# The mixer rewritten, the softmax phases' front and tail reordered, linear attention in 64-token chunks

**Profiler page.** The page is one execution under the profiler, slowest core; times in us unless marked ns, Lnnn a source line. Parts: engine busy times, 40 slices in busy tenths (PEclk is TensorE's granted clock), DMA queues, the critical chain, the costliest instruction groups (busy, mean ns, idle before and its releaser), DMA issues. The chain is left out here.

```text
span 342.1 us, 6409 instructions; the slowest of 8 cores (340.1 to 342.1 us)
## 1 busy us (share of the span) xinstructions
PE 292.0 (85%) x2514; PEld 160.0 (47%) x2514; DVE 218.4 (64%) x496; ACT 207.1 (61%) x365; POOL 104.4 (31%) x150
## 2 busy tenths in 40 slices
PE   0668445899999998899995999789999997899995
PEld 0532323433233243577783887333232334377775
DVE  3787966479888114786565646468889504497655
ACT  1048200468898933999862211357889862899891
POOL 1582213968887003122122032501101001112211
PEclk9999655999999999999997659999999999999999
DMA  4438500000000000000000000000000000000001
GB/s 92 91 73 239 189 0 3 0 1 3 0 2 2 0 2 0 2 1 2 2 3 0 2 0 2 2 0 0 2 2 1 2 2 1 0 2 2 0 3 33
DMA packets 11949, 6.50 MB, mean 19 GB/s; under 512 B 3176, under 2 KB 10896, under 8 KB 11920
## 3 DMA queue, kind: packets, MB, share of 16 engines
q1 hardware_dynamic: 11920, 6.10, 7.1%
HBM read 5.83 MB, written 0.26 MB: 18 GB/s over the span
## 5 line engine op out<-in xcount | busy, mean ns | idle before, releaser
L998 DVE TENSOR_REDUCE s_mx<-s_raw 128x2 f32<-128x1024 f32 x64 | 75.5, 1220 | 14.2 <-PE s_raw L1163 13.9
L1078 ACT ACTIVATE s_prob<-s_low 128x512 f32<-128x512 f32 x128 | 67.3, 603 | 6.4 <-PE s_low L1196 5.9
L1366 DVE TENSOR_TENSOR e_h_lo<-e_h_full,e_h_hi 128x512 bf16<-128x512 f32 x48 | 32.7, 691 | 27.7 <-ACT e_h_full L1469 27.7
L1462 ACT ACTIVATE e_h_hi<-e_hid,m_b 128x512 bf16<-128x512 f32 x64 | 47.5, 742 | 3.9 <-PE e_hid L1488 2.5
L1469 ACT ACTIVATE e_h_full<-e_hid,m_b 128x512 f32<-128x512 f32 x64 | 47.5, 743 | 0.0
L1502 PE MATMUL e_yps<-m_w_hi,e_h_hi 128*128 128x128 bf16 x232 | 41.5, 219 | 1.0 <-POOL e_h_lo L1547 1.0
L1504 PE MATMUL e_yps<-m_w_hi,e_h_lo 128*128 128x128 bf16 x232 | 41.5, 219 | 0.0
L1503 PE MATMUL e_yps<-m_w_lo,e_h_hi 128*128 128x128 bf16 x232 | 41.5, 219 | 0.0
L1196 PE MATMUL s_low<-s_q,s_k 32*128 32x512 bf16 x128 | 38.7, 380 | 2.4 <-ACT s_q L1068 2.4
L1547 POOL TENSOR_TENSOR e_h_lo<-e_h_full,e_h_hi 128x512 bf16<-128x512 f32 x16 | 18.6, 1160 | 70.1 <-ACT e_h_full L1469 70.1
L1210 PE MATMUL s_av<-s_prob,m_v_wide 128*32 128x256 f32 x512 | 39.2, 389 | 0.8 <-ACT s_av_s L1083 0.6
(11 more groups left out here) (337 smaller groups left out, 530.8 us busy)
## 6 DMA issues: line engine op xcount, KB each, us to landing
w_raw<-in_L_ffn_W SPq DMA_DIRECT2D x16, 256.0 KB, 6.4
m_x<-in_L_attn_x SPq DMA_DIRECT2D x1, 256.0 KB, 3.0
mx_phases<-in_L_attn_pos_phases SPq DMA_DIRECT2D x1, 256.0 KB, 6.2
out_x<-m_x SPq DMA_DIRECT2D x1, 256.0 KB, 2.3
m_w_g<-in_L_attn_Wg SPq DMA_DIRECT2D x1, 128.0 KB, 3.5
mx_w_raw<-in_L_ffn_weight SPq DMA_DIRECT2D x1, 64.0 KB, 2.6
m_ffn_bias<-in_L_ffn_bias SPq DMA_DIRECT2D x1, 64.0 KB, 5.9
m_w_pv<-in_L_attn_Wpv SPq DMA_DIRECT2D x1, 64.0 KB, 3.3
```

What stands on the lines that cost most here:

```text
L998: dve.tensor_reduce(mx[:, i, h:h + 2], raw[raw_turn(m) % 2][:, :, :], AX.X, ALU.max, negate=True)\
L1078: act.activation(prob[:, prob_slot(g, i) + first + place, :], low[low_turn(m, place) % 3][:, :], ACT.Exp)\
L1366: dve.tensor_tensor(h_lo[:, e % SETS, c, :], h_full[:, c, :], h_hi[:, e % SETS, c, :], ALU.subtract)\
L1462: act.activation(h_hi[:, e % SETS, c, :], hid[n % 4][:, :], ACT.Gelu_apprx_tanh, bias=m.b1[:, e, c:c + 1])
```

**Old kernel.**

| what | before |
|---|---|
| device time, median of 3 runs | 344.87 us (344.52 to 345.66) |
| the profiled execution's own time | 344.16 us |
| its span, slowest core | 342.1 us |
| busy PE / DVE / ACT / POOL | 292.0 / 218.4 / 207.1 / 104.4 us |
| mean granted TensorE clock, by core | 0.934 to 0.943 |
| mixer, 0 to 58.5 us | PE 30.0, DVE 40.1, ACT 17.0 us busy |
| first softmax phase and experts | 58.5 to about 181 us |
| linear attention | about 181 to 215.8 us |
| second softmax phase | 215.8 to 293.6 us |
| second experts | 293.6 to 342.1 us |

**Task.**

```python
x = L0_attn_x
x = x + 0.5 * _L0_ffn_ref(_layernorm(x, axis=-1), ...)    # ternary weight from mean |W|
x = x + _L0_attn_ref(_layernorm(x, axis=-1), ...)         # cos/sin tables, gates, cumsum over tokens
x = x + 0.5 * _L0_ffn_ref(_layernorm(x, axis=-1), ...)
x = x + 0.5 * _L1_ffn_ref(_layernorm(x, axis=-1), ...)    # softmax attention + 8 experts, top 2
x = x + _L1_attn_ref(_layernorm(x, axis=-1), ...)         # linear attention
x = x + 0.5 * _L1_ffn_ref(_layernorm(x, axis=-1), ...)
# _L1_attn_ref
W = jnp.cumsum(jnp.einsum('blhd,blhe->blhde', K, V), axis=1)
out = jnp.einsum('blhd,blhde->blhe', Q, W).reshape(B, L, D)
# _L1_ffn_ref
scores = jnp.einsum('bqhd,bkhd->bhqk', q, k) / jnp.sqrt(jnp.float32(Dh))
attn = jax.nn.softmax(scores, axis=-1)
x = x + ctx @ Wo
h1 = jax.nn.gelu(jnp.einsum('td,edf->etf', xt, W1) + b1[:, None, :])
ye = jnp.einsum('etf,efd->etd', h1, W2) + b2[:, None, :]
```

**Change tried.** In the mixer the residual rows and the bias rows go into the accumulation banks by matmuls, instead of by operations of VectorE and GpSimd; the norm reads the banks. The ternary weight is made of two comparisons behind the transpose, with its load ahead of the others, and the bias comes as one row. The cosine and sine parts are added by accumulating two sets of transposes; the running sum of the gate is made by matmuls with a causal matrix. Token groups are turned and copied in halves. `keep_busy` matmuls write banks that nobody reads. In the softmax phases the order of the front is written out, the table of exponentials is loaded at its start and that of GELU in the tail; the last group of values is turned, divided and projected in halves, and the residual goes in by a matmul. The first expert's low parts are all made by VectorE. Linear attention scores and masks each tile in two chunks of 64 tokens, with another state for the second chunk, and two output banks.

The diff, cut to its core; first the mixer, then softmax and experts, then linear attention.

```diff
-            def add_ffn(k, done, i):
-                dve.wait_ge(biased[k].sem, biased[k].at())
-                dve.wait_ge(ffn_ps[k].sem, ffn_ps[k].at(i + 1))
-                dve.scalar_tensor_tensor(out=m.x[:, i, :], in0=bank[i][:, 0:D], scalar=0.5,
-                                         in1=base[:, i, :], op0=ALU.mult, op1=ALU.add).then_inc(done.sem, 1)
...
+            def threshold():
 
                 dve.wait_ge(tern_loaded.sem, tern_loaded.at())
-                dve.tensor_scalar(m.half_bias[:, :], m.ffn_bias[:, :], 0.5, None, ALU.mult).then_inc(half_bias_done.sem, 1)
+                dve.tensor_scalar(half_alpha[:, 0:1], alpha[:, :], 0.5, None, ALU.mult).then_inc(alpha_done.sem, 1)
+                dve.tensor_scalar(half_alpha[:, 1:2], alpha[:, :], -0.5, None, ALU.mult).then_inc(alpha_done.sem, 1)
                 dve.wait_ge(mean_ps.sem, mean_ps.at())
-                dve.tensor_copy(delta[:, 0:1], small_bank[:, 0:1]).then_inc(delta_done.sem, 1)
-                dve.wait_ge(delta_done.sem, delta_done.at(1))
-                dve.tensor_scalar(delta[:, 1:2], delta[:, 0:1], -1.0, None, ALU.mult).then_inc(delta_done.sem, 1)
-                dve.tensor_scalar(w_pos[:, :], w_raw[:, :], delta[:, 0:1], None, ALU.is_gt).then_inc(over_done.sem, 1)
+                dve.tensor_copy(delta[:, :], small_bank[:, 0:1]).then_inc(delta_done.sem, 1)
+
+            def ternary_parts():
+
+                dve.wait_ge(weff_ps.sem, weff_ps.at())
                 dve.wait_ge(delta_done.sem, delta_done.at())
-                dve.tensor_scalar(w_neg[:, :], w_raw[:, :], delta[:, 1:2], None, ALU.is_lt).then_inc(over_done.sem, 1)
+                dve.wait_ge(alpha_done.sem, alpha_done.at())
+                dve.tensor_scalar(w_pos[:, :], w_bank[:, 0:P], delta[:, 0:1], half_alpha[:, 0:1],
+                                  ALU.is_gt, ALU.mult).then_inc(over_done.sem, 1)
+                dve.tensor_scalar(w_neg[:, :], w_bank[:, 0:P], -1.0, delta[:, 0:1],
+                                  ALU.mult, ALU.is_gt).then_inc(over_done.sem, 1)
+
+            def ternary_sum():
+
                 dve.wait_ge(over_done.sem, over_done.at())
...
+            norm_stats("a", row_tile)
+            threshold()
+            norm_apply("a", row_tile, z, (0, 1))
+            ternary_parts()
+            norm_apply("a", row_tile, z, (2, 3))
+            ternary_sum()
...
-            def position_retrieval():
-                dve.wait_ge(pv_done.sem, pv_done.at())
-                dve.wait_ge(tables.sem, tables.at())
-                dve.tensor_tensor(cos_in[:, :], pv[:, :], m.pos_cos[:, :], ALU.mult).then_inc(pos_in.sem, 1)
-                dve.tensor_tensor(sin_in[:, :], pv[:, :], m.pos_sin[:, :], ALU.mult).then_inc(pos_in.sem, 1)
+            def position_memory():
+                dve.wait_ge(mixer_loaded.sem, mixer_loaded.at())
+                dve.wait_ge(pv_ps.sem, pv_ps.at())
+                for n, (dst, table) in enumerate(((cos_in, m.pos_cos), (sin_in, m.pos_sin))):
+                    dve.wait_ge(tables.sem, tables.at() if n == 0 else tables.at(1))
+                    dve.scalar_tensor_tensor(out=dst[:, :], in0=pv_bank[:, :], scalar=m.b_pv[:, 0:1], in1=table[:, :],
+                                             op0=ALU.add, op1=ALU.mult).then_inc(pos_in.sem, 1)
+                dve.wait_ge(zeros_done.sem, zeros_done.at())
...
-                dve.tensor_tensor_scan(gate_sums[:, :], ones_row[:, :], gate[0:1, :], 0.0, ALU.add, ALU.add)\
-                    .then_inc(gcum_done.sem, 1)
...
-                dve.tensor_tensor(key_c[:, :], cos_in[:, :], sin_in[:, :], ALU.add).then_inc(kvr_done.sem, 1)
...
-            norm_stats("c", m.x, x2_done, add_retrieval)
-            norm_apply("c", m.x, z)
-            for i in range(NT):
-                add_ffn("c", x3_done, i)
+            norm_stats("c", out_tile, out_ps)
+            norm_apply("c", out_tile, z, range(NT))
+            for c, pair in enumerate(PAIRS):
+                dve.tensor_copy(m.x[:, pair, :], tile3(out_bank[c][:, 0:HALF], 2)).then_inc(x2_done.sem, 1)
+            for c, pair in enumerate(PAIRS):
+                dve.wait_ge(x2_done.sem, x2_done.at(c + 1))
+                dve.wait_ge(ffn_ps["c"].sem, ffn_ps["c"].at(c + 1))
+                dve.tensor_tensor(m.x[:, pair, :], tile3(last_bank[c][:, 0:HALF], 2), m.x[:, pair, :], ALU.add)\
+                    .then_inc(x3_done.sem, 1)
...
+            def keep_busy(times, where):
+
+                for _ in range(times):
+                    pe.matmul(where[:, :], m.ident_bf[:, :],
+                              m.m_split[:, 0, :, :, :].rearrange("p t h c -> p (t h c)"), start=True, stop=True)
...
+            def add_rows(where, src):
+
+                pe.matmul(where[:, 0:HALF], m.ident[:, :], src.rearrange("p t d -> p (t d)"),
+                          start=True, stop=False, skip_group_check=True)
+
+            def add_bias(where, row, factor, opens=False):
+
+                for i in range(2):
+                    pe.matmul(where[:, i * D:(i + 1) * D], factor, row, start=opens and i == 0, stop=False,
+                              skip_group_check=True)
+
+            def tokens_by(w, k, where, done):
+
+                for c in range(2):
+                    pe.wait_ge(zt_done[k].sem, zt_done[k].at(c + 1))
+                    for i in range(2 * c, 2 * c + 2):
+                        last = pe.matmul(in_bank(where, i), m.u_t[:, 1 + i * P:1 + (i + 1) * P], w[:, :],
+                                         start=False, stop=True, skip_group_check=True)
+                    last.then_inc(done.sem, 1)
+
...
+            def turned_sum(out, first, second, ready, done):
+
+                for n, src in enumerate((first, second)):
+                    pe.wait_ge(ready.sem, ready.at(n + 1))
+                    for i in range(NT):
+                        last = pe.matmul(out[:, i * P:(i + 1) * P], src[:, i * P:(i + 1) * P], m.ident[:, :],
+                                         start=(n == 0 and i == 0), stop=(n == 1), skip_group_check=True)
+                last.then_inc(done.sem, 1)
+
+            turned_sum(pv_bank, cos_in, sin_in, pos_mul, pos_ret_ps)
+            pe.wait_ge(causal_done.sem, causal_done.at())
+            pe.wait_ge(gate_one_done.sem, gate_one_done.at())
...
-            tokens_by(m.w_eff, "c", ffn_ps["c"])
+            add_rows(out_bank[0], base[:, pair_of(0), :])
+            add_bias(out_bank[0], m.bo_row[:, :], one)
+            keep_busy(5, x_bank[1])
+            pe.wait_ge(scal_done.sem, scal_done.at())
+            add_rows(out_bank[1], base[:, pair_of(1), :])
+            add_bias(out_bank[1], m.bo_row[:, :], one)
+            keep_busy(2, x_bank[1])
+            turned_sum(turn_bank[0], key_in_s, key_in_c, key_mul, key_ret_ps)
+            pe.wait_ge(pw_done.sem, pw_done.at())
+            add_bias(last_bank[0], m.ffn_row[:, :], half, opens=True)
+            keep_busy(6, x_bank[1])
+            pe.wait_ge(bl_done.sem, bl_done.at())
+            add_bias(last_bank[1], m.ffn_row[:, :], half, opens=True)
+            turn("bl", z, x_bank, 0)
+            turn("bl", z, x_bank, 1)
+            tokens_by(m.w_o, "bl", out_bank, out_ps)
+            pe.wait_ge(lin_done.sem, lin_done.at())
+            keep_busy(6, w_bank)
+            turn("c", z, x_bank, 0)
+            turn("c", z, x_bank, 1)
+            tokens_by(m.w_eff, "c", last_bank, ffn_ps["c"])
...
```

```diff
-            divide(NG - 1)
-
-
-            dve.wait_ge(y_done.sem, y_done.at())
+                    g = TURN_AT.index(t)
+                    divide(g, raw[values_turn(g) % 2][:, 0, :], slice(0, NT), g + 1)
+            dve.wait_ge(av_part.sem, av_part.at())
+            dve.tensor_copy(av_s[:, HALF:S], last_av[1]).then_inc(avs_second.sem, 1)
             for c, pair in enumerate(PAIRS):
+                divide(NG - 1, last_turned[c], pair, NG + c)
+
+
+            for c, pair in enumerate(PAIRS):
+                dve.wait_ge(wo_ps.sem, wo_ps.at(c + 1))
                 for i in range(NT)[pair]:
-                    dve.wait_ge(wo_ps.sem, wo_ps.at(i + 1))
-                    dve.tensor_tensor(m.y[:, i, :], out_bank[i][:, 0:D], m.y[:, i, :], ALU.add)\
-                        .then_inc(y2_done.sem, 1)
...
+            act.activation(warm[:, 0:1], m.half_pi[:, :], ACT.Exp, scale=-1.0)
...
-            take_rows(0)
-            act.wait_ge(v_ps.sem, v_ps.at())
-            act.activation(m.v_wide[:, :, :, 0:DH], av[:, :].rearrange("p (t h d) -> p t h d", t=NT, d=DH), ACT.Copy)\
-                .then_inc(v_done.sem, 1)
-            for g in range(1, NG):
+            for g in range(NG):
                 take_rows(g)
 
-            act.activation(warm[:, :], m.half_pi[:, :], ACT.Exp, scale=-1.0)
             for t in range(STEPS + SHIFTED_LAG):
                 if t in COPY_AT:
                     take_values(COPY_AT.index(t))
...
                     exponentials(t - SHIFTED_LAG)
                 if t % PAIRS_IN_HALF == SHIFT_AT and t < STEPS:
```

(190 more changed lines are left out.)

564 lines of the change are left out of this document (297 added, 267 removed).

**Forecast.** The prediction took the kernel as a chain of phases whose gains add up as each phase's own path shortens. Terms of 12, 11, 1 and 8 us sum to 32, less 2 given back: 344.9 - 30 = 315 us, between 305 and 326.

**After the run.** Run time went down by 8.3%.

The changed kernel takes 316.54 us (median of 4 runs, 316.08 to 317.2) against 345.26 us before in the same comparison: 28.7 us less, a ratio of 0.9166 with a 95% interval of 0.9133 to 0.9199. Its profiled execution has a span of 314.5 us on the slowest core, against 342.1 us. In some executions of any of these kernels the cores of one die show a lower clock and the time is some per cent longer; all medians and ratios here are of the executions without that.

The account below looks back on a forecast made before the run.

Parts of the forecast that it names:

- Gains in single phases add up: Whole kernel: a chain of phases, so single gains add up as far as each phase's own path gets shorter.
- Mixer, 12 us forecast: Mixer: loads 3 us, projection 2.5 us, scan with sums and copies 3 us, residuals and tail halves 3.5 us.
- loads, to the statistics of the first residual: Mixer start: the first step needs only the weight, not the broadcast bias ScalarE awaited until 8.20 us; 3 us.
- from there to the position part (the projection read in its bank): Mixer: VectorE reads the projection in its bank instead of waiting 3.07 us for a copy; 2.5 us.
- tail, from the first blend: Mixer's tail: residuals by matmul and work in halves; 3.5 us.
- 3 us for the scan with two sums of 0.69 us and the small copies: Mixer: dropping the 1.21 us gate scan from VectorE's chain, with two sums and small copies, gains 3 us.
- Softmax fronts and tails, 11 us forecast for both phases: Both softmax phases: table loads off ScalarE's chain, reordered fronts 2.5 us each; table, halves and residual in tails 3 us each.
- Linear attention, 8 us forecast: Linear attention: half the masked area, more parallel tiles and fillers that hold the clock give 8 us.
- The experts, 1 us forecast: Experts: the first expert's low part gives 1 us in all.
- Fillers stand in front of real work and some gains will hide behind another engine, so I give back 2 us: Whole kernel: 2 us taken off the summed gain of 32 us for fillers and hidden gains.
- The other side, 352 us: Slower case, chance 0.03: costly small matmuls, low clock; linear attention and mixer add 15 us, tables and loads give 8.

**Why the prediction was right, and in which steps it was not.**

**Outcome.** The forecast was 315 us; the kernel takes 316.5 us and was 345.3. There is no single cause: four shortenings add up along one chain, mixer 9.5, softmax 10.2, linear attention 6.7, experts 1.2 us on the slowest core's trace. Part of it is one lever, TensorE's clock: with only the filler matmuls of the mixer and of linear attention left out the kernel took 327.18 us, so they carry 10.6 of the 28.7 us, 8.2 of them in linear attention. That the forecast was only 1.5 us off is in part luck: one of its terms was 6.4 us too large and others 4.1 us too small.

**"Gains in single phases add up."** Nearly: of a shorter stretch only 0.4 us were given back in the exponentials behind it, and the trace fell by 27.6 us as the device time did by 28.7. But parts put back cost somewhat more than they had given: the mixer of before alone costs 11.7 us, the softmax phases of before 13.3, linear attention of before 6.3, which is 31.3 us together, without the experts, and not 28.7. The intervals of these times are 1.1 to 1.7 us to either side, so the sum alone proves little; the traces show where a part of it comes from. A front behind the old mixer takes 17.68 us at a granted clock of 0.85 instead of 16.61. With the old softmax phases the untouched linear attention fell to a clock of 0.89 on the slowest core and took 30.64 us instead of 27.51. So TensorE's clock couples the phases. Loads play a part too: with the old mixer put back the slowest core had its bias 2.0 us later than in the kernel before.

**Mixer, 12 us forecast: too large, for one term that had the wrong sign.** On the slowest cores it gave 9.5 us, as the mean of eight cores 9.8.

| step | forecast | slowest cores | mean of 8 |
|---|---|---|---|
| loads, to the statistics of the first residual | 3 | 4.5 | 2.9 |
| from there to the position part (the projection read in its bank) | 2.5 | 3.7 | 3.7 |
| from there to the first blend of the retrieved parts (scan, sums, copies) | 3 | -3.4 | -1.2 |
| tail, from the first blend | 3.5 | 4.75 | 4.4 |

The loads were sized well: the slowest core of the kernel before began its weight at 8.20 us, the mean core at 6.80, and now it is 3.92 and 4.08. The second row also holds a norm and transposes in halves, so the 3.7 us are not the projection's alone. Of the tail's gain 3.4 us came without any filler.

The step that failed is "3 us for the scan with two sums of 0.69 us and the small copies". The stretch took 14.87 us before (28.03 to 42.90) and takes 18.26 us now (19.88 to 38.14). VectorE has 2.2 us less work in it, but idles 6.45 us where it idled 0.84: 2.08 us for the gate's columns, 3.19 us for the sums of the key parts, and three short waits. The forecast set nothing against the gain for the work that TensorE got in exchange: two sets of position sums, two sets of key sums (1.05 and 1.06 us), the gate's columns and its running sum, the residuals, the biases and the fillers. When VectorE's chain got shorter, TensorE and ScalarE behind it became the ones that end last.

Some 2 us of that loss go with the clock. Every core had its granted clock at 0.50 once in the mixer, for some 3 us. On the slowest core and one other this was from 28 to 31 us, and the two sets of position sums took 1.96 and 1.91 us; on the other six cores it came later, and they took 1.16 and 1.06. There the stretch is 15.6 to 17.2 us long, against 14.9 to 15.6 before, so the 3 us are missing there too. Moving the key sums ahead of the bias and two fillers cut the wait to 1.66 us and did nothing for the kernel (316.64 us), as the next fillers were then in the way.

**Softmax fronts and tails, 11 us forecast for both phases: right.** The fronts gave 2.8 and 2.5 us (2.5 forecast), the tails 2.7 and 2.9 (3 forecast), in all 10.9 us. What was not forecast is that the exponentials take 0.37 us longer in each phase, so the two phases give 10.2 us. With the old softmax phases back the fronts were 19.12 and the tails 14.06 us again. The single parts of a front or a tail were not run apart, so that the table load is a part of it is read from the timelines. The table loads are 1.28 us each in both kernels; in the tail the next activation starts 1.29 us after the load does (113.02 after 111.73). The Trainium skill, "ScalarE: Activation LUTs", section "What ACT_TABLE_LOAD costs", has 1283 ns for the load and 1380 ns more for a drain at a switch. The load agrees; a drain of that size is not in these rows, and the measurement decides.

**Linear attention, 8 us forecast: a little too large, 6.7 us.** The prediction named half the masked area, more parallel tiles and fillers that hold the clock, and gave them one price. The runs take them apart. Without fillers the chunked phase takes 35.71 us at a clock of 0.63, longer than the unchanged one, which took 33.35 us at 0.80 when put back alone. With twenty fillers the old units take 28.82 us where the clock holds. The fillers are worth 8.2 us in the new phase and 4.5 in the old, the chunks 1.3 us with the clock held and nothing without. These 1.3 us include another number and other places of fillers. In kernel time the old units with fillers are 4.2 us behind the changed kernel (320.73 us), as three of their cores lost the clock and none of the changed kernel's did.

TensorE shows two levels here: a granted clock of 0.50 at the end of the old mixer, where it was busy for 8.20 of 17.63 us, and 1.00 where fillers closed the gaps. The Trainium skill, "TensorE: Matmul & The Clock Gate", section "What's actually happening", says that an array that has been idle gets half its clock, 1.2 GHz, and a busy one 2.4 GHz. The traces of those two stretches agree. The busy time alone does not foretell it, though: in the changed kernel's mixer the clock of the slowest core fell to 0.50 at 28 us, while TensorE had been busy in full in every microsecond from 18 us on, and on most cores it fell at another place. What made it fall is not shown.

**The experts, 1 us forecast:** 0.55 and 0.67 us, right.

**"Fillers stand in front of real work and some gains will hide behind another engine, so I give back 2 us".** The terms summed to 32 us and the trace has 27.6, so 4.4 us had to be given back. The scan's term is 6.4 us short (3 us forecast, 3.4 us the other way), linear attention 1.3 us and the exponentials 0.75 us; loads, projection, tail and experts gave 4.1 us more than forecast. Fillers in front of real work are a small part of it: on the slowest core the order of one bias and two fillers made 1.5 us of a wait, and putting them behind the key sums won nothing.

**The other side, 352 us,** had small matmuls as dear as large ones and the clock down in spite of the fillers. The clock stayed up, at a mean of 0.995 on all cores. And the smaller matmuls are cheaper: at full clock a unit of scores takes 0.66 us in 8 instructions where it took 1.16 us in 16, and the masked product of a tile 0.86 us in 64 instructions where it took 1.08 us in 32. Even with the clock down the chunked phase took 35.71 us, 1.5 us more than before, so the 15 us set against the change were too many.

**What to carry to other kernels.**

Where handovers leave TensorE idle, read the granted clock of the stretch before redesigning its work: the redesign of linear attention was worth 1.3 us with the clock held and cost time without, and the fillers in it were worth 8.2 us. Read it on all cores: the slowest one counts, and a dip costs 2 us at one place and half a microsecond at another. Work that is taken from one engine has a price on the one that gets it, and belongs in the sum. A chain made shorter on one engine hands the end to another, and an order written by hand, with its fillers, has to be read again from the new trace: what each filler stands in front of. A phase hands its clock on: here the slower mixer made the next front 1.1 us longer, though its code was the same.

**What the runs showed of the hardware.**

The loss of the clock differs between the cores of one execution, and in two of these kernels came in one size. In the old linear phase with fillers five cores took 28.82 or 28.83 us and three 31.80 to 31.85; in the new linear phase behind the old softmax phases it was 27.48 and 27.49 us on two cores and 30.60 to 30.65 on the other six. In the changed kernel's mixer every core lost it once for some 3 us, at three different places. As the slowest core is the metric, one core that loses it in linear attention costs the kernel 3 us.

The granted clock does not show the first slow stretch. Two windows and three matmul rows of the changed kernel, all f32 matmuls of 128x512 (each is two instructions):

```profile
16.00:20.00 4.00, 3.90 (x5) 1.85 (x6) 3.86 (x11) 3.97 (x7) 1.26 (x1) 1.00 0.26 33
...
166.70:172.00 5.30, 4.99 (x19) 2.13 (x20) 3.18 (x16) 2.06 (x3) 1.99 (x6) 1.00 0.02 5
```

```profile
17.94 1.91 PE L792 MATMUL mx_bank<-m_u_t,m_w_g 128*128 128x512 f32 x2
...
21.26 1.02 PE L794 MATMUL mx_bank<-m_u_t,m_w_mk 128*128 128x512 f32 x2
...
171.91 1.02 PE L2035 MATMUL li_both<-li_y_t,m_w_lin 128*128 128x512 f32 x2
```

Both windows read 1.00, but the pair takes 1.91 us in the one and 1.02 us in the other, about the ratio of the two levels, and 1.02 us already at 21.26 us. So for the matmuls of the changed kernel before some 21 us (in the one before such a pair still takes 1.91 us at 23.20) the durations, not the clock row, tell the level. That stretch of the mixer runs slow in both kernels; no run here tried to warm it.
